# Moving two VectorE multiplications inside a pipelined round, with the orders of GpSimd and ScalarE changed to match

## The edit

In VectorE's queue the first gain moves from the end of the round, where it was for pair n + 3, to the head of the next round (pair n + 2 there), behind the transpose of the probabilities. The second gain moves from behind the copy of the logits to behind the softmax's subtraction, ahead of z. In GpSimd's queue the additions for h and h_biased go to the head of the round, for pair n + 2; the addition for y1 goes behind the first root. The wait on z now stands only before h_biased, whose ring has four slots in place of five. In ScalarE's queue the copy of oT goes ahead of the second normalisation. TensorE's queue and all shapes stay as they were.

```diff
--- before.py
+++ after.py
@@ -1264,12 +1264,11 @@
                 return part.enter_context(nc.psum_tensor(name, shape, F32))
 
             G = P // 32
-            KEPT = RING + 1
             by_batch, other_sb = sb1("fa_by_batch", [P, 4, P]), sb1("fa_other", [P, P])
             mask, bv = sb1("fa_mask", [P, 32]), sb1("fa_bv", [P, P])
             out_bias, h_bias = sb1("fa_out_bias", [P, D]), sb1("fa_h_bias", [P, D])
             xin, h = sb1("fa_x", [P, RING, 2, D]), sb1("fa_h", [P, 2, D])
-            h_biased = sb1("fa_h_biased", [P, KEPT, 2, D])
+            h_biased = sb1("fa_h_biased", [P, RING, 2, D])
             stats, mv = sb1("fa_stats", [P, 2, 2, 6]), sb1("fa_mean_var", [P, 2, 2, 2])
             scaled = sb1("fa_scaled", [P, 2, 2, D])
             negated, shifted = sb1("fa_negated", [P, 2, 2]), sb1("fa_shifted", [P, 2, 2])
@@ -1387,21 +1386,21 @@
                         rstd_done[k].mark(pool.tensor_tensor(offset[:, k, :], negated[:, k, :], rstd[:, k, :], ALU.mult))
 
                     for n in range(-3, PAIRS + 2):
+                        if exists(n + 2):
+                            gained_done[0].wait(pool, n + 3)
+                            hT_ps_done.wait(pool, n + 2)
+                            h_done.mark(pool.tensor_tensor(h[:, :, :], scaled[:, 0], two(consts[:, 0, :]), ALU.add))
+                            z_done.wait(pool, n - 1)
+                            h_biased_done.mark(pool.tensor_tensor(h_biased[:, (n + 2) % RING], scaled[:, 0], two(h_bias[:, :]), ALU.add))
+                        if exists(n + 3):
+                            root(0, n + 3)
                         if exists(n - 2):
                             gained_done[1].wait(pool, n - 1)
                             y1_stored.wait(pool, 16 * (n - 2))
                             y1T_ps_done.wait(pool, n - 3)
                             y1_done.mark(pool.tensor_tensor(y1[:, n % 2], scaled[:, 1], two(rows[:, 3, :]), ALU.add))
-                        if exists(n + 3):
-                            root(0, n + 3)
                         if exists(n - 1):
                             root(1, n - 1)
-                        if exists(n + 3):
-                            gained_done[0].wait(pool, n + 4)
-                            hT_ps_done.wait(pool, n + 3)
-                            z_done.wait(pool, n - 1)
-                            h_done.mark(pool.tensor_tensor(h[:, :, :], scaled[:, 0], two(consts[:, 0, :]), ALU.add))
-                            h_biased_done.mark(pool.tensor_tensor(h_biased[:, (n + 3) % KEPT], scaled[:, 0], two(h_bias[:, :]), ALU.add))
 
                 @block.scalar
                 def _(act):
@@ -1420,13 +1419,13 @@
                         normed_done[k].mark(last)
 
                     for n in range(-3, PAIRS + 4):
-                        if exists(n - 2):
-                            y1_done.wait(act, n - 2)
-                            normalise(1, n - 2, z)
                         if exists(n - 1):
                             oT_ps_done.wait(act, n)
                             mha_ps_done.wait(act, n - 1)
                             oT_done.mark(act.copy(oT[:, :, :], oT_ps))
+                        if exists(n - 2):
+                            y1_done.wait(act, n - 2)
+                            normalise(1, n - 2, z)
                         if exists(n + 2):
                             hT_ps_done.wait(act, n + 3)
                             v_ps_done.wait(act, n + 2)
@@ -1569,11 +1568,11 @@
                             o_ps_done.wait(dve, n)
                             probT_done.mark(dve.transpose(probT[:, :, :, :].rearrange("p h t k -> p (h t k)"),
                                                           prob[:, :, :, :].rearrange("p h t k -> p (h t k)")))
+                        if exists(n + 2):
+                            gain(0, n + 2, consts[:, 1, :])
                         if exists(n - 4):
                             logit_ps_done.wait(dve, n - 3)
                             logit_done.mark(dve.tensor_copy(logits[:, (n - 4) * 2:(n - 4) * 2 + 2, :], logit_ps))
-                        if exists(n - 2):
-                            gain(1, n - 2, rows[:, 2, :])
                         if exists(n + 3):
                             x_in[(n + 3) % RING].wait(dve, 32 * ((n + 3) // RING) + 32)
                             measured = measure(0, xin[:, (n + 3) % RING])
@@ -1591,11 +1590,13 @@
                             steps.wait(top_at)
                             shifted_done.mark(dve.tensor_tensor(score[:, :, :, :], score[:, :, :, :],
                                                                 top[:, :, :].unsqueeze(3).to_broadcast([P, NH, 2, 32]), ALU.subtract))
+                        if exists(n - 2):
+                            gain(1, n - 2, rows[:, 2, :])
                         if exists(n - 1):
                             mha_ps_done.wait(dve, n)
                             h_biased_done.wait(dve, n)
                             normed_done[1].wait(dve, n - 1)
-                            z_done.mark(dve.tensor_tensor(z[:, :, :], mha_ps, h_biased[:, (n - 1) % KEPT], ALU.add))
+                            z_done.mark(dve.tensor_tensor(z[:, :, :], mha_ps, h_biased[:, (n - 1) % RING], ALU.add))
                             z_done.wait(dve, n)
                             z_measured = measure(1, z)
                         if exists(n):
@@ -1608,8 +1609,6 @@
                             oT_ps_done.wait(dve, n)
                             o_done.mark(dve.tensor_tensor(o[:, :, :].rearrange("p t (h d) -> p t h d", h=NH), o_ps[:, :, :, 0:DH],
                                                           rden[:, :, :].unsqueeze(3).to_broadcast([P, 2, NH, DH]), ALU.mult))
-                        if exists(n + 3):
-                            gain(0, n + 3, consts[:, 1, :])
 
 
         RING3 = 4
```

## What the kernel has to compute

```python
def _ln(x, g, b, eps=1e-05):
    mu = jnp.mean(x, -1, keepdims=True)
    v = jnp.mean((x - mu) ** 2, -1, keepdims=True)
    return (x - mu) * jax.lax.rsqrt(v + eps) * g + b

def _mha(x, w, b, ow, ob):                       # L, N, D = 8, 1024, 128 here; 4 heads of 32
    L, N, _ = x.shape
    qkv = x @ w.T + b
    q, k, v = jnp.split(qkv, 3, axis=-1)
    rh = lambda t: t.reshape(L, N, H, HD).transpose(1, 2, 0, 3)
    q, k, v = (rh(q), rh(k), rh(v))
    scores = jnp.einsum('nhld,nhmd->nhlm', q, k) / np.float32(np.sqrt(HD))
    attn = jax.nn.softmax(scores, axis=-1)
    o = jnp.einsum('nhlm,nhmd->nhld', attn, v).transpose(2, 0, 1, 3).reshape(L, N, D)
    return o @ ow.T + ob
...
y1 = _ln(x + _mha(x, in_proj_w, in_proj_b, out_proj_w, out_proj_b), ln1_g, ln1_b)
y2 = _ln(y1 + _moe(y1, wg, w1, b1, w2, b2), ln2_g, ln2_b)      # _moe begins with the logits y1 @ wg
...
h = _layernorm(x, axis=-1) * (1 + cb) + sb
x = x + gb * _L1_ffn_ref(h, ...)
```

## The kernel as it stood

| | before |
|---|---|
| time, median of 3 runs (lowest to highest) | 3110.68 us (3109.91 to 3114.71) |
| the profiled execution, its span | 3111.22 us, 3109.4 us |
| TensorE busy, whole span | 2705.8 us (87%) |
| VectorE busy, whole span | 2260.7 us (73%) |
| ScalarE busy, whole span | 1415.9 us (46%) |
| GpSimd busy, whole span | 839.5 us (27%) |
| 2740 to 2800 us, inside the block: TensorE, VectorE, ScalarE, GpSimd busy | 48.34, 38.06, 34.75, 40.51 of 60 us |
| the same stretch, granted TensorE clock | 0.86 of full |

### One profiled run, no edit

The page is one execution under the profiler, slowest core; times in us unless marked ns, Lnnn a source line. Parts: engine busy times, 40 slices in busy tenths (PEclk is TensorE's granted clock), DMA queues, the critical chain, the costliest instruction groups (busy, mean ns, idle before and its releaser), DMA issues. The chain is left out here.

```text
span 3109.4 us, 96649 instructions
## 1 busy us (share of the span) xinstructions
PE 2705.8 (87%) x40820; PEld 2383.2 (77%) x40820; DVE 2260.7 (73%) x5021; ACT 1415.9 (46%) x3164; POOL 839.5 (27%) x1084
## 2 busy tenths in 40 slices
PE   4777787389999999999999999999999997678776
PEld 3555555389999999999999999998999986567522
DVE  4999999476777677767776777667776773566499
ACT  2555555044444454445444544444444443455344
POOL 2444444011121112111211112111211121566276
PEclk8999999699999999999999999999999999788899
DMA  2011110300000000000000000000000000311133
GB/s 61 29 30 30 30 30 24 71 4 8 11 9 7 7 9 11 7 7 8 12 8 7 7 13 7 7 7 13 8 7 7 11 6 17 104 58 54 41 102 89
DMA packets 106000, 76.19 MB, mean 25 GB/s; under 512 B 10096, under 2 KB 102896, under 8 KB 105456
## 3 DMA queue, kind: packets, MB, share of 16 engines
q1 hardware_dynamic: 105584, 70.14, 8.0%
HBM read 48.15 MB, written 21.95 MB: 23 GB/s over the span
## 5 line engine op out<-in xcount | busy, mean ns | idle before, releaser
L1164 DVE TENSOR_TENSOR l_v<-l_ring,l_ks 64x512 f32<-64x512 f32 x1024 | 706.1, 690 | 452.0 <-PE l_ring L1026 438.3
L946 ACT ACTIVATE l_qa<-l_ring 64x512 f32<-64x512 f32 x1024 | 638.1, 623 | 619.3 <-PE l_ring L1026 610.3
L1024 PE MATMUL l_ring<-l_hT_hi,l_w_hi 128*128 128x256 f32 x3072 | 896.4, 292 | 19.4 <-DVE l_v L1164 10.4
L1026 PE MATMUL l_ring<-l_hT_hi,l_w_lo 128*128 128x256 f32 x3072 | 859.5, 280 | 0.0
L1025 PE MATMUL l_ring<-l_hT_lo,l_w_hi 128*128 128x256 f32 x3072 | 859.4, 280 | 0.0
L916 POOL TENSOR_TENSOR l_qa<-l_qa,l_rden 128x384 f32<-128x384 f32 (+1 forms) x320 | 279.2, 884 | 1327.7 <-DVE l_rden L1176 939.6
L1024 PEld LDWEIGHTS l_ring<-l_hT_hi,l_w_hi 128*128 128x128 f32 x3072 | 577.8, 188 | 58.5 <-DVE l_qa L1178 20.5
L1025 PEld LDWEIGHTS l_ring<-l_hT_lo,l_w_hi 128*128 128x128 f32 x3072 | 579.2, 189 | 0.2 <-issue 0.2
L1026 PEld LDWEIGHTS l_ring<-l_hT_hi,l_w_lo 128*128 128x128 f32 x3072 | 578.9, 188 | 0.0
L1069 PE MATMUL l_o_ps<-l_qa,l_wo 64*128 64x128 f32 x8192 | 491.3, 272 | 2.4 <-DVE l_qa L1178 2.4
L1069 PEld LDWEIGHTS l_o_ps<-l_qa,l_wo 64*128 64x128 f32 x8192 | 467.4, 185 | 19.0 <-issue 2.5
(11 more groups left out here) (224 smaller groups left out, 3156.5 us busy)
## 6 DMA issues: line engine op xcount, KB each, us to landing
l_staged<-L_wqkv SPq DMA_DIRECT2D x32, 192.0 KB, 2.8
l_x<-x SPq DMA_DIRECT2D x64, 64.0 KB
x<-l_y SPq DMA_DIRECT2D x64, 64.0 KB
l_h<-x SPq DMA_DIRECT2D x64, 64.0 KB
l_xres<-x SPq DMA_DIRECT2D x64, 64.0 KB
l_wo<-L_wo SPq DMA_DIRECT2D x2, 2048.0 KB, 17.9
x<-l_xres SPq DMA_DIRECT2D x64, 64.0 KB
fa_x<-x SPq DMA_DIRECT2D x64, 64.0 KB, 2.3
```

The costliest lines, as they stand in the source:

```text
L946: last = act.activation(qa[half(ab), :, heads_of(u, par), :].rearrange("p t c s -> p c t s"), ps, ACT.Relu, scale=SCALE)
L1024: pe.matmul(ps[:, c], w_hi[:, cols], hi, start=True, stop=False)
L1026: last = pe.matmul(ps[:, c], w_lo[:, cols], hi, start=False, stop=True)
L1164: last = dve.tensor_tensor(v[half(ab), :, heads_of(u, par), :].rearrange("p t c s -> p c t s"), ps, scale, ALU.mult)
```

## Expected

No engine is full; queue order and a ring of waits set the round. About a third of 1.77 us of waiting, 0.55 us, times 33 rounds is 18 us: 3110.7 - 18 = 3093 us, range 3082 to 3107.

## Measured

Change in run time: -0.43%.

| | before | after |
|---|---|---|
| time, median of 7 runs (lowest to highest) | 3110.68 us (3108.44 to 3114.71) | 3097.62 us (3091.67 to 3103.16) |
| the profiled execution's span | 3109.4 us | 3097.3 us |
| z of the first pair to z of the last, 31 rounds | 216.85 us | 204.96 us |
| all engines' work in the 31 rounds: TensorE, VectorE, ScalarE, GpSimd busy | 171.4, 135.5, 119.3, 140.2 us | 168.9, 134.7, 116.4, 140.9 us |
| granted TensorE clock in the 31 rounds | 0.84 | 0.84 |

The ratio is 0.9957, 95% interval 0.9946 to 0.9969: faster by 0.31 to 0.54%. The 31 rounds give 11.89 of the 12.1 us by which the two spans differ, with nearly the same work in them and the same granted clock. What went is waiting.

What follows compares the result with a forecast made beforehand.

Steps and rivals of the forecast that it cites:

- the 1.98 us that the prediction read: VectorE's masking addition began 1.98 us after its scores were ready, because the queue stood 1.49 us before the second gain.
- The ring: Feed-forward's attention half: queue order and waits through VectorE, GpSimd, ScalarE and TensorE set a round's length; no engine is full.
- 6.86 us for a round: Length of an attention round, read from two rounds that took 13.71 us from z to z.
- The sum: Attention rounds: 0.55 us saved in each of 33 rounds, 18 us in all, giving 3093 us.
- a third of the wait before the gains: VectorE: about a third of up to 1.77 us a round is saved, 0.55 us, an estimate; other legs catch part.
- let z wait for a low clock: TensorE at a lower clock lets z wait, one of the legs that catch part of the saving; no size given.
- Both gains at stake: VectorE: waits before second gain (1.06 us a round) and first (0.71), up to 1.77 us a round, are at stake.
- its input long there: VectorE: at the next round's head the first gain finds its input long there; its wait was 0.71 us.
- The copy of oT ahead of the second normalisation: ScalarE: copy no longer stands behind the normalisation, so output projection and z should come sooner; no size given.
- The other side: TensorE's turn of h waits 0.3 us a round for GpSimd, gains' waits move to z: 3120 us; slower has 0.08.

## Afterwards

### Why the prediction was right in direction, and its sum too large

The forecast was 3093 us, 3082 to 3107, and the kernel took 3097.62 us, against 3110.68.

**Main cause.** VectorE's multiplication by the second gain stood in its queue ahead of the masking of the scores, and waited there for ScalarE's second normalisation. Moved behind the softmax's subtraction, by itself (with the GpSimd addition that follows it), it took the kernel to 3100.11 us, ratio 0.9961 (0.9945 to 0.9977), against 0.9957 (0.9946 to 0.9969) for the whole change. In a plain round, one at a granted clock of 1.00 in which TensorE never stops without a releaser in the profile, the masking had begun 0.92 us after its scores were ready and now begins 0.05 us after. This step held, though the 1.98 us that the prediction read came from a longer round.

**The ring.** The prediction said that no engine is full and that a ring of waits (a closed chain by which one round releases the next) sets the round. It held, though the prediction did not say which ring, and the two traces show it: before, from gain to gain through masking, mean, root, first normalisation, copies, and the second normalisation, 6.38 us; after, from scores to scores, with TensorE's scores product in place of the second normalisation and the gain, 5.72 us. The moved work is still done, but beside the ring. The prediction's 6.86 us for a round was the mean of one of 6.27 and one of 7.44, whose granted clock was 0.77 and whose z waited 0.99 us for an output projection of 1.06 us in place of 0.61; the plain round took 6.38.

**The sum, the step that was mis-sized.** It took 0.55 us off each of 33 rounds, 18 us. Measured between the first z and the last are 11.89 us in 31 rounds, 0.38 each. The 0.55 was a third of the wait before the gains, a share with no ring behind it, and it ran over all rounds alike. That it comes near the 0.66 us between the two rings is luck. In the 20 rounds in which TensorE doesn't stop the change took off 13.73 us, 0.69 each, more than forecast. In the 11 others, where TensorE stands 0.5 to 2.4 us within its own instructions, rounds got no shorter (7.95 us before, 8.12 after): there z waits for TensorE in both kernels. The prediction let z wait for a low clock and had not seen the stops. With half of the small matmul instructions (and the second tile's attention) left out of both kernels, no such stop was left and the distance between them was 28.5 us instead of 13. By the traces it was 0.99 us a round, of which 0.33 come from a shorter scores product, which only the changed kernel's ring contains. The other 0.66 in 31 rounds would be 20 us, so the stops took back some 9 us, an estimate from these numbers.

**Both gains at stake.** It counted the waits before both, up to 1.77 us a round. Only the second counted: with the first gain alone at the next round's head the kernel took 3111.67 us, ratio 1.0002 (0.9992 to 1.0012). Its wait at the end of a round was slack that the ring left over. Nor was its input long there at the new place: in the changed kernel it still waits 0.32 us each time (0.71 before).

**The copy of oT ahead of the second normalisation.** The prediction had it bring z forward. In the kernel before, by itself, it cost 28 us (3139.88 us against 3112.21, ratio 1.0096, 1.0079 to 1.0113): the normalisation for which the blocking gain waits then stood behind a copy that waits for TensorE. With the gain moved it does no harm, and putting the old order back in the changed kernel gave 3100.67 us (ratio 0.9963, 0.9949 to 0.9977), 3 us more, which the intervals don't set apart. So this is a step that was wrong for the order alone and is unproven for the whole.

**The other side.** The prediction's way to a slower kernel was that TensorE's turn of h would wait for GpSimd. It didn't: each kernel has a single such wait, 5.38 us before the first turn of h, while the pipeline fills (2655.95 before, 2654.17 after), and none in the rounds behind it.

### What to carry to other kernels

In a software pipeline, look for an instruction of an old pair that stands in a queue ahead of an instruction of the pair that everyone waits for: its wait is paid by the whole ring, while the same wait at another place costs nothing. Follow one plain round through all engines until it closes, before and after, and take the gain from the two ring lengths; a share of idle time is no measure of it. Try each part of a change alone: an order that did no harm within this change cost 28 us by itself, more than twice what the change gives. Then count the rounds that something else sets, for the gain ends there.

### What the runs showed of the hardware

TensorE stopped for up to 2.4 us inside runs of independent small matmuls, where the profile shows no releaser, after the same number of matmuls in both kernels (47 of 64 records in one round of each). The stops vanished when half of these instructions were left out, and 10 of the 12 in the kernel before were in those runs. The DMA rows tie them to the loading of code. The page of the kernel after has a queue of the kind "instruction" with packets of 16 KB (the row has packets, MB and share of the 16 DMA engines):

```profile
q8 instruction: 323, 5.29, 0.7%
```

With 2048 matmuls and as many weight loads left out it is 306 packets (307 with the change), so this queue carries TensorE's instructions. In the block one starts every 5 to 6 us. All 24 stops of 0.5 us or more, 12 in the kernel before and 12 in the kernel after, end 2.2 to 2.8 us after the start of one of these packets. For the stop of 2743.84 to 2745.98 the DMA view 2743:2744 has

```profile
q8 instruction: 1, 0.02, 7.9%
```

with its start at 2743.37, and the next one comes after the stop. About two thirds of the packets are followed by no such stop. So the likely cause, by their timing, is that TensorE had used up its code before the next packet was there; no run changed the loading alone. By the Trainium skill, "Runtime: NRT & Kernel Launch", section "Instruction fetch mechanics", an engine streams its code in blocks while it runs, at a cost that is mostly hidden. The trace agrees on the blocks, but here, with 64 records of short matmuls in 0.75 us, the cost wasn't always hidden.

After the stop at 2744 us in the kernel after, TensorE's granted clock is halved. The windows view around it (the last three figures are the granted clock, the DMA share and GB/s):

```profile
2742.00:2744.00 2.00, 1.64 (x113) 1.37 (x114) 1.55 (x8) 0.97 (x4) 1.56 (x4) 1.00 0.46 136
2744.00:2746.00 2.00, 0.02 (x4) 0.02 (x3) 0.75 (x3) 0.49 (x2) 1.75 (x5) 0.86 0.04 8
2746.00:2748.00 2.00, 2.00 (x25) 1.93 (x25) 0.06 (x1) 0.92 (x3) 0.46 (x1) 0.50 0.19 66
2748.00:2750.00 2.00, 2.00 (x13) 1.83 (x11) 1.93 (x9) 1.25 (x5) 0.57 (x3) 0.79 0.19 63
2750.00:2752.00 2.00, 1.78 (x117) 1.51 (x120) 1.46 (x6) 0.97 (x5) 1.92 (x4) 1.00 0.28 76
```

From 1.00 (2.4 GHz) it is at 0.50 (1.2 GHz) behind the 2.14 us stop and back at 1.00 in the stretch from 2750; the output projection takes 1.06 us at the low clock and 0.61 at the full one. That the clock falls after idleness is what the Trainium skill, "TensorE: Matmul & The Clock Gate", section "What's actually happening", states, and the trace agrees.

GpSimd's power (the step of the root that raises to -0.5) on 128x2 elements took 0.70 us at 2738.12 in the kernel before, ahead of the first normalisation, and 0.90 us at 2764.38 in the kernel after, where the moved gain (2764.30 to 2764.72) had begun just before it; between 2700 and 2850 its mean rose from 696 to 856 ns. One of the two in a round is in the ring, so this took back a part of the gain. What counts is which begins first. Between 2690 and 2850, in these two kernels and the two in which one gain alone was moved, 96 powers ran beside a gain. The 48 that began with it or up to 0.27 us after it took 0.76 to 0.95 us; the 48 that began 0.05 us or more ahead of it took 0.69 or 0.70. The Trainium skill, "GPSIMD Engine Reference", section "1. Specifications", has GpSimd share its SBUF interfaces with VectorE, with contention when a VectorE instruction has two SBUF inputs, as these gains have; the traces agree.
